# Routing steps in five groups instead of eight, behind the next tile's maxima, with a written order for the table rows

**Profile.** The page is one execution under the profiler, slowest core; times in us unless marked ns, Lnnn a source line. Parts: engine busy times, 40 slices in busy tenths (PEclk is TensorE's granted clock), DMA queues, the critical chain, the costliest instruction groups (busy, mean ns, idle before and its releaser), DMA issues.

```text
span 566.9 us, 11608 instructions
## 1 busy us (share of the span) xinstructions
PE 421.7 (74%) x2952; PEld 331.1 (58%) x2952; DVE 434.9 (77%) x2033; ACT 365.5 (64%) x1056; POOL 331.9 (59%) x571
## 2 busy tenths in 40 slices
PE   3576575576852898678998888628999999999900
PEld 2354354454541333357887777415999999999800
DVE  6899999999987389866889998880556665566626
ACT  3675688676762698726998775323777777777600
POOL 7377767777764153554323665563477777777530
PEclk9996587767665899978999998758999999999965
DMA  9950110100000000019920000001132222222139
GB/s 244 238 144 19 44 37 20 38 20 20 1 1 1 1 0 2 0 37 369 384 76 21 21 21 21 20 12 39 40 77 76 67 76 66 77 75 72 51 127 345
DMA packets 49807, 42.50 MB, mean 75 GB/s; under 512 B 29288, under 2 KB 43280, under 8 KB 49360
## 3 DMA queue, kind: packets, MB, share of 16 engines
q1 hardware_dynamic: 44256, 29.40, 17.7%
q0 software_dynamic: 4768, 10.28, 5.8%
q10 hardware_dynamic: 720, 2.10, 0.9%
HBM read 32.07 MB, written 9.70 MB: 74 GB/s over the span
## 4 chain that ended last, share of the span: by engine, by line
DVE 51%; PE 16%; issue 10%; POOL 9%; ACT 7%; DVEq 3%; DMA 3%; SPq 0%; POOLq 0%; ACTq 0%
PE bank L721 13%; DVE R L1469 7%; DVE EPB L1475 6%; POOL rsx L706 4%; DVE wT L1964 3%; DVE oT L1892 3%; DVE o_t L1953 3%; DVE st L1977 2%; DVEq L1951 2%; ACT R L1306 2%; DMA WR<-result 2%; POOL rsx L705 2%; DVE tmp L1972 2%; PE bank L1019 2%; DVE EPB L1507 2%
## 5 line engine op out<-in xcount | busy, mean ns | idle before, releaser
L721 PEld LDWEIGHTS bank<-xT,EPB 128*128 128x128 f32 x624 | 75.6, 192 | 3.5 <-issue 1.5
L721 PE MATMUL bank<-xT,EPB 128*128 128x128 f32 x624 | 76.1, 275 | 1.1 <-ACT xT L1403 1.1
L721 PE MATMUL bank<-R,K 128*128 x312 | 73.6, 379 | 0.0
L721 PEld LDWEIGHTS bank<-R,K 128*128 128x128 f32 x312 | 56.3, 190 | 6.1
L1964 DVE SCALAR_TENSOR_TENSOR wT<-tmp,mvx,R 128x256 f32<-128x256 f32 x39 | 19.7, 506 | 43.9 <-POOL rsx L706 43.9
L1469 DVE MAX8 R<-EPB 128x8 f32<-128x32 f32 x512 | 51.9, 176 | 1.5 <-ACT EPB L1146 1.4
L714 POOL DMA_INDIRECT wT<-tokens,tab x39 | 41.5, 1064 | 15.7 <-DMA tab<-slot_table 8.3
L486 POOL TENSOR_SCALAR rs<-mv 128x1 f32<-128x1 f32 (+1 forms) x68 | 16.3, 240 | 54.8 <-DVE mv L1430 29.2
L699 POOL DMA_INDIRECT result<-wT,tab x39 | 40.2, 1030 | 12.2 <-issue 10.6
L1400 ACT ACTIVATE EPB<-WR 128x1024 f32 x39 | 42.0, 1078 | 6.5 <-DVE tile_r L1941 6.2
L487 POOL TENSOR_TENSOR rs<-rs,minus_half 128x1 f32<-128x1 f32 (+1 forms) x68 | 41.7, 613 | 5.7
(11 more groups left out here) (273 smaller groups left out, 1264.5 us busy)
## 6 DMA issues: line engine op xcount, KB each, us to landing
WR<-in_fside_Bx8xSxS_dram SPq DMA_DIRECT2D x16, 256.0 KB, 2.9
WR<-in_L_ffn_w_dram SPq DMA_DIRECT2D x2, 2048.0 KB, 12.3
R<-in_L_ffn_w_dram SPq DMA_DIRECT2D x2, 2048.0 KB, 21.8
X<-in_x_dram SPq DMA_DIRECT2D x4, 512.0 KB, 5.6
tokens<-XN SPq DMA_DIRECT2D x16, 128.0 KB
WR<-result SPq DMA_DIRECT2D x3, 512.0 KB, 7.2
WR<-result ACTq DMA_DIRECT2D x3, 512.0 KB, 7.6
out_dram<-X SPq DMA_DIRECT2D x3, 512.0 KB, 6.3
```

The source lines that it names most:

```text
L721: return nc.tensor.matmul(out, lhsT, rhs, start=start, stop=stop)
```

**Starting point.**

| | before |
|---|---|
| median time | 566.72 us |
| profiled execution, its time | 568.97 us |
| its span | 566.9 us |
| mean granted TensorE clock | 0.859 |
| VectorE busy, share of the span | 77% |
| TensorE busy | 74% |
| GpSimd busy | 59% |
| 290 to 340 us: TensorE, VectorE, GpSimd busy | 43.98, 46.37, 24.02 us of 50 |
| 340 to 372 us: TensorE, VectorE, GpSimd busy | 22.20, 28.31, 17.75 us of 32 |
| granted clock in these two stretches | 1.00, 0.80 |

**Computes.**

```python
x = x + tanh(g_xattn[1]) * xattn(layernorm(x), ctx, ctx, mask, ...)   # 16 heads, 64 keys
x = x + tanh(g_ffn[1])   * moe(layernorm(x), gate_w, w1, b1, w2, b2, ln_g, ln_b)

def moe(xt, ...):                       # 8 experts, 2 for each token
    scores = xt @ gate_w
    ew, ei = top_k(scores, 2);  ew = softmax(ew)
    ...                                 # each chosen expert: gelu MLP, residual, layernorm
    return weighted sum of the two experts' rows
```

**Change tried.** Five groups of 5, 4, 3, 2 and 2 tiles replace eight of 3, 3, 3, 2, 1, 1, 2 and 1. `sum_choices` runs one pass after `choose` for the groups that end before tile 12, and in the same pass after that. On VectorE the maxima of the next tile stand ahead of all routing steps that follow the reciprocal. GpSimd's table rows follow two written lists: one tile ahead of the inverse deviation in passes 10 to 16, and one or two behind it in passes 12, 14, 15, 16, 18 and 20. KEEP_E goes from 29 to 34.

```diff
-    KEEP_X, KEEP_H, KEEP_E = (7, 8), (12, 20), 29
+    KEEP_X, KEEP_H, KEEP_E = (7, 8), (12, 20), 34
...
-    GROUPS = ((0, 3), (3, 6), (6, 9), (9, 11), (11, 12), (12, 13), (13, 15), (15, 16))
+    GROUPS = ((0, 5), (5, 9), (9, 12), (12, 14), (14, 16))
...
-    SUM_AT = [t1 + 4 if t1 < 9 else t1 + 3 for _, t1 in GROUPS]
+    SUM_AT = [t1 + 4 if t1 < 12 else t1 + 3 for _, t1 in GROUPS]
     RANK_AT = [a + 1 for a in SUM_AT]
...
+    PUT_FIRST = {10: 0, 11: 1, 12: 2, 13: 4, 14: 5, 15: 7, 16: 9}
+    PUT_LAST = {12: (3,), 14: (6,), 15: (8,), 16: (10, 11), 18: (12, 13), 20: (14, 15)}
...
-                for t in range(NT):
-                    t0, t1 = GROUPS[GROUP_OF[t]]
-                    if it == RANK_AT[GROUP_OF[t]] and t == t0:
-                        put(t)
+                if it in PUT_FIRST:
+                    put(PUT_FIRST[it])
                 t = it - 1
                 if 0 <= t < NT:
                     rstd(4, t, t + 1, 1e-5, rs3_ready)
-                for t in range(NT):
-                    t0, t1 = GROUPS[GROUP_OF[t]]
-                    if it == RANK_AT[GROUP_OF[t]] + (t - t0) // 3 and t > t0:
-                        put(t)
+                for t in PUT_LAST.get(it, ()):
+                    put(t)
...
                     V.tensor_tensor(out, PS[6][:, 0:D], out, ALU.mult).then_inc(o1_ready, 1)
+                if 0 < it + 1 < NT:
+                    masked_scores(it + 1)
                 for g, (t0, t1) in enumerate(GROUPS):
                     if it == RANK_AT[g]:
                         slots(g)
...
                         if it == SUM_AT[g]:
                             mark_best(g)
                             sum_choices(g)
-                if 0 < it + 1 < NT:
-                    masked_scores(it + 1)
```

**Estimate beforehand.** VectorE bounds the second attention and gains 3.2 us by pass 14, but GpSimd's table rows set the stage's end, near 383.2 us as before; with the experts unchanged, the forecast was 566.6 us, range 564.8 to 568.6.

**Outcome.** New time over old: 1.0037, so close to no change.

The changed kernel took 570.37 us (median of 20 runs, 567.77 to 572.04); the kernel before, run beside it, took 568.48 us (median of 20, 566.61 to 570.43). The ratio is 1.0037, 95% interval 1.0024 to 1.0050: slower by about 2.1 us. So everything here is counted from that reciprocal.

What follows compares the result with a forecast made beforehand.

Steps and rivals of the forecast that it cites:

- the sum of passes 6 to 13: Second attention, bounded by VectorE: passes 6 to 13 were to take 53.4 us, not 56.64, so pass 14 starts 3.2 us earlier.
- the strongest way to the slower side: Rows ahead of the inverse deviation in passes 10, 14 and 15 delay ScalarE's normalisation about 1 us a pass: 568.6 us.
- the end is set by the table's rows on GpSimd: From about 350.9 us, 22 DMAs (28.4 us) and three inverse deviations (3.9 us) run back to back, ending near 383.2.
- the gain from the maxima ahead: On VectorE in the second attention, a long set of steps no longer holds back the exponentials; no separate size given.
- the added matmuls fill a wait: Five more matmuls of KEEP_E on TensorE fill part of the longer wait for the rows and end before the first tokens.

**Why the prediction was wrong.**

I had predicted 566.6 us, no change beyond 0.2%, with a range that ended at 568.6 us, 1.9 us above the time of before as it was then known (566.72 us). Measured were 570.37 us and a ratio of 1.0037, about 2.1 us slower; before, run beside it, took 568.48 us.

Three facts are needed for what follows. In each pass VectorE takes the maxima of the next tile's scores, the steps of the routing that fall into the pass, and the statistics of a tile's residual. GpSimd writes the routing table in small indirect DMAs, two for each tile (its rows), and in between takes the inverse deviation that ScalarE needs in each pass of the second attention to normalise a tile. And TensorE runs matmuls that nothing reads to hold its clock until the experts' first tokens come.

**The main cause.** Two rows of the table, those of tile 0, stand on GpSimd ahead of the inverse deviation of pass 10. Their weights come at 322.84 us and the statistics of the residual at 323.91, so the rows take GpSimd just when the inverse deviation could begin: it starts at 326.39, 2.48 us late. ScalarE waits 3.60 us for it and holds up the copies behind it, passes 11 and 12 take 7.14 and 8.32 us, and all that follows is late. With these rows alone moved behind the inverse deviation the two passes took 5.30 and 7.70 us and the first tokens came 2.60 us sooner, more than the whole loss of 2.04; with 42 matmuls that nothing reads as well, in place of 34, the kernel came to 0.9973 of before (0.9954 to 0.9993) in place of 1.0037 (1.0024 to 1.0050). The written order of the rows is not to blame: with the old rule and five groups, where tile 0's rows stand ahead of the inverse deviation too, the ratio was 1.0023 (1.0004 to 1.0043). What is new is the place of the maxima. In the kernel before they stood between the weights and the statistics, and the inverse deviation behind tile 0's rows was 0.56 us late; with the maxima moved ahead and nothing else changed it was 2.48 us late, as in the changed kernel.

**The step that failed: the sum of passes 6 to 13.** I had put them at 53.4 us, 3.2 less than the 56.64 of before. They took 55.5, only 1.15 less, so pass 14 began 2.05 us later than forecast. The sum for VectorE's own work was right, if not each pass of it: with tile 0's rows out of the way the same passes took 53.0 us, pass 11 5.30 (I had 6.5) and pass 12 7.70 (I had 7.2). Of the single passes, 8 and 9 took 7.63 and 7.16 us (I had 7.6 and 6.9), and 11 and 12 took 7.14 and 8.32 (I had 6.5 and 7.2). I had named this wait as the strongest way to the slower side, at about 1 us a pass and 568.6 us in all, and had left it out of the sum. It belonged in the sum: a pair of rows that takes GpSimd 2.6 us, ready 1.1 us before the statistics, delays an inverse deviation that ScalarE needs in every pass. Of the passes that I had named for it (10, 14 and 15) only pass 10 counted; in 14 and 15 ScalarE waited 3.75 and 4.12 us, but there the table's rows were the later path.

**Right: the end is set by the table's rows on GpSimd.** I had put eleven tiles' rows and three inverse deviations back to back behind the weights of tiles 5 to 8, 32.3 us from 5.3 us into pass 14. It was 31.6 us from 5.6 us in. From the last row's start to the tokens it took 9.19 us in place of 8.88 (8.6 to 9.3 in all the traces); no run shows why. VectorE was ahead by 3.04 us at pass 16 and knew the tile numbers 1.87 us sooner, and none of it reached the tokens: the last row left 1.74 us later than before. So what delays pass 14 goes on to the end: with tile 0's rows moved, pass 14 began 2.45 us sooner and the tokens came 2.60 sooner. With tiles 5 to 8 in two groups and the clock held, the tokens came 2.35 us sooner than in the changed kernel and the ratio was 1.0008 (0.9990 to 1.0026): GpSimd's idle 4.78 us before these weights is a second way to win the loss back (that the timed runs gain by it is likely, not shown: the intervals just overlap). The two don't add: with both taken away (34 matmuls) the ratio was 1.0021 (1.0000 to 1.0042), as the steps of one group more fill pass 10 on VectorE to 7.80 us.

**Wrong: the gain from the maxima ahead.** I had counted on them to take away the delay of the exponentials. Moved alone, with eight groups, they gave a ratio of 0.9994 (0.9977 to 1.0012), and pass 14 began 0.4 us later than before: 0.75 us was gained in passes 7 and 8, and 1.02 us lost in passes 9 and 10, where they brought on the delay of the inverse deviation. That the sum of passes 6 to 13 came out at 53.0 us without that delay is in part luck, since I had set no separate term for either. How much of VectorE's gain comes from the fewer groups alone was not run.

**Right: the added matmuls fill a wait.** The wait from the moment that the tile numbers (which rows and which expert each of the 39 tiles has) are known to the tokens grew from 7.9 to 11.8 us, and 34 matmuls ended 1.7 us before the tokens with the clock still high. With 29 they ended 3.1 us before, the granted clock was 0.50 in the 8 us from 392 on, that is 1.2 GHz and not 2.4, and the kernel took 1.0073 of before. The Trainium skill says, in "TensorE: Matmul & The Clock Gate", Part 1, that a clock gate follows how busy TensorE has recently been and passes half of the clock pulses in its idle state and all in its busy one. This case's traces agree, with 1.00 after a gap of 1.7 us and 0.50 after one of 3.1.

**Open.** With tile 0's rows moved and 34 matmuls the trace had the tokens 2.6 us sooner, but the timed ratio, 1.0015 (0.9992 to 1.0039), showed about half of that, and its interval overlaps that of the changed kernel; with 42 matmuls the ratio was 0.9973. In the profiled execution with 34 a gap of 2.15 us left the clock high, in another kernel one of 2.42 us did not. That in part of the timed runs the clock fell is a possible reason, but no record shows it: the mean granted clocks of those runs, 0.838 to 0.859, do not go with their times. The changed kernel was not timed with 42 matmuls either, so how much of its own 2.1 us is the clock in part of the runs stays open; that its trace has 2.04 us of loss with the clock high speaks for a small share.

**What to carry to other kernels.**

When small slow operations of a helper engine are put ahead of one that a third engine waits for in each pass, write down when the inputs of each are ready: here a pair of 1.3 us DMAs, whose inputs came 1.1 us before those of the awaited operation, delayed it by 2.48 us, and the next two passes took 2.45 us longer together. And do so again when the work of another engine is reordered: here it was the move of the maxima that brought the two so close. Before work is grouped into fewer, later batches, sum what the consumer of the batches has still to do after the last large one arrives; here 31.6 us on GpSimd made VectorE's lead of 3 us worthless. And a run that shortens a wait filled with matmuls that nothing reads must be timed with the fill fitted to it, or a fall of the clock can hide the answer: with too few of them a gain of 2.1 us at the first tokens was lost again behind them.

**What the runs showed of the hardware.**

- TensorE's clock after a gap without matmuls between the filler and the experts: granted 1.00 in the 8 us from 392 on after gaps of 1.7, 2.15 and 2.3 us, but 0.57, 0.69 and 0.50 after 2.42, 3.9 and 3.1 us, each in one trace. After the gap of 2.42 us the first matmuls (0.42 us for two) were still as short as at the full clock, the next of the kind took 0.63. From the tokens to the end it then took 178.7, 178.0 and 179.9 us against 175.8: 2.2 to 4.1 us more, about as much as either wait that the experiments were about.
- An indirect DMA of 128 rows of 12 bytes keeps GpSimd for 0.96 us and the next begins 1.27 us after its start; the first after another kind of instruction takes mostly 1.08 us, the very first of the table 1.25. That was the same in each order of the rows that was run.
- The reciprocal of pass 5, ahead of all that was changed, began at 283.96 to 287.69 us in the eleven traces, 3.7 us apart. Two spans of one execution each would have given 0.6 us for a difference of 2.04.
